# Expert weights of layers two and three in 8 KB runs, read back by every fourth column

### What is the reference?

```python
h = relu(einsum('bsd,edo->ebso', x, w1) + b1[:, None, None, :])
h = relu(einsum('ebso,eop->ebsp', h, w2) + b2[:, None, None, :])
y = relu(einsum('ebso,eop->ebsp', h, w3) + b3[:, None, None, :])
v = einsum('ebso,bse->eo', y, w_tok)
out = einsum('bse,eo->bso', ind, v)
```

### What does the change do?

Layers 2 and 3 take their weights as layer 1 does, in 8 KB runs: partition p holds rows 4p to 4p+3. For the inputs of these layers to match, layers 1 and 2 must write feature 4j+m to partition j of group m: their output group m takes weight columns m, m+4, m+8, and so on. Layer 3 keeps its contiguous columns. The biases of layers 1 and 2 are turned once more in that order into a new tile at the front, and the picking of the bias columns is split in two.

```diff
+        BF = sb("bias_by_four", [P, C, 2 * E])
...
+                    def turn_by_four(u):
+                        for c in range(C):
+                            mm = nc.tensor.transpose(bank(u)[:, c * NROWS:(c + 1) * NROWS], rows[:, c:D:C],
+                                                     ident[0:NROWS, 0:NROWS])
+                        return mm
...
-        expert_w = [first_w] + [g[f"L0_ffn_w{i}"].rearrange("e (c p) o -> p e c o", p=P) for i in (2, 3)]
+        expert_w = [first_w] + [g[f"L0_ffn_w{i}"].rearrange("e (p c) o -> p e c o", c=C) for i in (2, 3)]
...
-                first_bias = ROWS["L0_ffn_b1"]
                 for c in range(C):
-                    of_expert = BT[:, c, first_bias:first_bias + NL * E].rearrange("p (l e) -> p l e", e=E)
-                    step(nc.vector.tensor_tensor(picked[:], mine[:].unsqueeze(2).to_broadcast([P, MT, NL, E]),
-                                                 of_expert.unsqueeze(1).to_broadcast([P, MT, NL, E]), ALU.mult))
+                    for of_expert, l0, l1 in ((BF[:, c, :], 0, 2), (BT[:, c, B1 + 2 * E:B1 + 3 * E], 2, NL)):
+                        step(nc.vector.tensor_tensor(
+                            picked[:, :, l0:l1, :], mine[:].unsqueeze(2).to_broadcast([P, MT, l1 - l0, E]),
+                            of_expert.rearrange("p (l e) -> p l e", e=E).unsqueeze(1).to_broadcast([P, MT, l1 - l0, E]),
+                            ALU.mult))
                     step(nc.vector.tensor_reduce(bsel[:, c], picked[:], AX.X, ALU.add))
...
-                            mm = nc.tensor.matmul(acc(n)[:, m, :], w[:, n % SLOTS, k, m * P:(m + 1) * P],
+                            columns = slice(m, D, C) if l < NL - 1 else slice(m * P, (m + 1) * P)
+                            mm = nc.tensor.matmul(acc(n)[:, m, :], w[:, n % SLOTS, k, columns],
                                                   rhs, start=k == 0, stop=k == C - 1,
                                                   skip_group_check=True)
```

More of the change, by code:

```diff
@@ L566, in program @@
         BV = ROWS["L0_attn_bv"]
+        B1 = ROWS["L0_ffn_b1"]
         HALF_TURN = [(i + HD // 2) % HD for i in range(HD)]
-        FRONT = ([("x", b) for b in range(BS)] + [("bias", 0), ("bv", 0)] + [("wq", c) for c in range(C)]
+        FRONT = ([("x", b) for b in range(BS)] + [("bias", 0), ("by4", 0), ("bv", 0)] + [("wq", c) for c in range(C)]
                  + [("rope", 0), ("x", 4), ("rope", 1), ("x", 5), ("rope", 2), ("x", 6), ("x", 7), ("rope", 3)]
@@ L578, in front_stage @@
             at = {u: n for n, u in enumerate(turns)}
-            single = ("bias", "bv_out")
+            single = ("bias", "by4", "bv_out")
             LOWS = [sum(u[0] not in single for u in turns[:n + 1]) for n in range(len(turns))]
@@ L597, in view @@
                     return bank(u)[:, 0:C * NROWS]
+                if u[0] == "by4":
+                    return bank(u)[:, 0:C * NROWS].rearrange("p (c r) -> p c r", c=C)[:, :, B1:B1 + 2 * E]
                 if u[0] == "bv":
@@ L606, in target @@
                     return BT[:, :, :].rearrange("p c r -> p (c r)")
+                if u[0] == "by4":
+                    return BF[:, :, :]
                 if u[0] == "bv":
@@ L690, in _ @@
                             kept(pe, turns[at[u] - 4])
-                        {"x": turn_x, "bias": turn_bias, "bv": turn_bv, "bv_out": project_bv}.get(u[0], turn_weight_chunk)(
+                        {"x": turn_x, "bias": turn_bias, "by4": turn_by_four, "bv": turn_bv, "bv_out": project_bv}.get(u[0], turn_weight_chunk)(
                             u).then_inc(turned, 1)
```

### What does the profiler show before the change?

One profiled execution on the slowest core, in us unless ns is written; L12 is line 12 of the kernel. 1 busy time (PEld: TensorE's weight loads), 2 busy tenths in 40 slices (PEclk: granted clock), 3 DMA queues, 4 the chain that ended last, 5 costly groups with the idle time before them and its releaser, 6 DMA issues. The chain is left out here.

```text
span 996.2 us, 19309 instructions
## 1 busy us (share of the span) xinstructions
PE 920.9 (92%) x7627; PEld 740.7 (74%) x7627; DVE 455.6 (46%) x1034; ACT 331.8 (33%) x846; POOL 249.7 (25%) x306
## 2 busy tenths in 40 slices
PE   5999999989998979999999989999888899999994
PEld 5977776666775634579999989987765578999532
DVE  3973454224443548012323343245367631656576
ACT  3422323235553124111221222234286621121374
POOL 5451111022555207000000000004074403000265
PEclk9999999989999979999999999997979998999996
DMA  9993000245631907249999999920040032981001
GB/s 256 381 349 115 2 2 2 100 157 195 240 126 69 337 1 261 54 149 314 296 302 345 309 323 336 349 71 5 18 140 3 2 120 99 306 269 43 1 17 50
DMA packets 84937, 162.27 MB, mean 163 GB/s; under 512 B 16611, under 2 KB 28404, under 8 KB 80240
## 3 DMA queue, kind: packets, MB, share of 16 engines
q1 hardware_dynamic: 82528, 156.80, 48.1%
q0 software_dynamic: 2320, 4.25, 1.4%
HBM read 129.05 MB, written 31.97 MB: 162 GB/s over the span
## 5 line engine op out<-in xcount | busy, mean ns | idle before, releaser
L2106 PE MATMUL ps<-ffn_h,ffn_w 128*128 128x128 f32 x1280 | 147.3, 275 | 2.0 <-DMA ffn_w<-in_L_ffn_w_dram 1.9
L2106 PEld LDWEIGHTS ps<-ffn_h,ffn_w 128*128 128x128 f32 x1280 | 144.8, 192 | 2.8 <-DMA ffn_w<-in_L_ffn_w_dram 2.8
L2106 PE MATMUL ps<-ffn_xh,ffn_w 128*128 128x128 f32 x640 | 76.6, 279 | 4.0 <-DVE ffn_xh L2177 2.2
L2106 PEld LDWEIGHTS ps<-ffn_xh,ffn_w 128*128 128x128 f32 x640 | 74.7, 195 | 5.0 <-issue 2.9
L2185 DVE TENSOR_SCALAR ffn_h<-ps,tile_bias 128x128 f32<-128x128 f32 x80 | 22.5, 344 | 107.7 <-PE ps L2106 107.7
L2142 ACT ACTIVATE ffn_y<-ffn_y 128x128 f32<-128x128 f32 x80 | 23.8, 298 | 120.3 <-DVE ffn_y L2209 120.3
L2241 POOL TENSOR_TENSOR ffn_gates<-ffn_gates_raw,tile_expert 128x32 f32<-128x32 f32 x20 | 4.9, 251 | 232.7 <-DMA ffn_gates_raw<-expert_rows 166.8
L1418 POOL TENSOR_TENSOR ctx_low<-shelf,ctx_high 128x1024 fp32r<-128x1024 f32 (+2 forms) x24 | 42.9, 1818 | 66.7 <-ACT ctx_high L1371 33.5
L1526 PE MATMUL ps<-x_qT,ctx_ct 128*128 128x100 f32 (+1 forms) x384 | 46.4, 284 | 2.3 <-PEq L137 2.0
L1526 PEld LDWEIGHTS ps<-x_qT,ctx_ct 128*128 128x128 f32 (+1 forms) x384 | 45.0, 197 | 3.7 <-issue 3.2
L2828 POOL TENSOR_TENSOR att_e<-att_e,decay 100x400 f32<-100x400 f32 x32 | 32.7, 1032 | 44.9 <-DVE att_e L2679 44.9
(11 more groups left out here) (461 smaller groups left out, 2092.3 us busy)
## 6 DMA issues: line engine op xcount, KB each, us to landing
ffn_w<-in_L_ffn_w_dram SPq DMA_DIRECT2D x60, 1024.0 KB, 9.2
shelf<-in_ctx_dram SPq DMA_DIRECT2D x12, 1280.0 KB
expert_rows<-nothing SPq DMA_DIRECT2D x1, 14820.0 KB, 49.5
context_turned<-ctx_ct SPq DMA_DIRECT2D x8, 1444.0 KB, 7.1
ctx_ct<-context_turned SPq DMA_DIRECT2D x8, 1444.0 KB, 12.0
ctx_lent<-in_ctx_dram SPq DMA_DIRECT2D x4, 1280.0 KB
x_wo<-in_L_xattn_Wo_dram SPq DMA_DIRECT2D x1, 2048.0 KB, 8.2
x_wv<-in_L_xattn_Wv_dram SPq DMA_DIRECT2D x1, 2048.0 KB, 12.9
```

The costliest lines, as they stand in the source:

```text
L2106: mm = nc.tensor.matmul(acc(n)[:, m, :], w[:, n % SLOTS, k, m * P:(m + 1) * P], rhs, start=k == 0, stop=k == C - 1, skip_group_check=True)
```

### How long did it take before?

| | |
|---|---|
| times of three runs | 987.32, 995.39, 994.3 us (median 994.3) |
| profiled execution, span | 996.2 us |
| TensorE matmul busy | 920.9 us (92%) |
| TensorE weight load busy | 740.7 us (74%) |
| VectorE / ScalarE / GpSimd busy | 46% / 33% / 25% |
| expert stage (first to last matmul of L2106) | 438.3 to 662.9 us |
| weight DMAs of the expert stage | 60 of 1024 KB, 9.2 us median from issue to landing |

### Did it help?

Slower: a run takes 15.7% more time than it did.

The kernel after the change takes 1147.99 us (median of 4 runs, 1147.27 to 1148.8) against 992.5 us before (median of 4). The ratio is 1.1572 with a 95% interval of 1.1536 to 1.1607: about 155 us slower.

What follows compares the result with a forecast made beforehand. The prediction took TensorE to bound the kernel where the change acts. From 994 us it took 5 us of returned waits and added 1 us of extra work, giving 990 us, with a range of 984 to 1125 us.

Steps and rivals of the forecast that it cites:

- What bounds the stage: Expert stage: TensorE is the limit, without a gap from 520 to 560 us, 0.110 us a pair of matmul and weight load.
- matmuls that move 100 columns: Expert stage: 288 matmuls at 0.115 us each, as with 128 columns, so loads set the pace and nothing hides a slower one.
- What the 8 KB runs return: Expert stage: 40 of 60 loads get longer runs; at most 8.5 us of TensorE waits return, 5 us counted.
- the 4 us net of the forecast: Whole kernel: 5 us returned in the expert stage less 1 us of added work, 994 to 990 us.
- Whether a strided load is slower: Expert stage: 1280 of 1920 weight loads read every fourth fp32 value; the trace could not decide whether they take longer.
- the slow case: Expert stage: strided loads take twice as long, 141 us more, some 1125 us; chance 0.38 of slower by over 1%.
- the case without a penalty: Expert stage: strided weight loads cost no more than contiguous ones, 990 us; chance 0.37 of a time within 1%.
- VectorE's transpose of the gathered rows: Sign from VectorE's 16-byte reads: 1.09 us for 512 columns against 0.31 us for 128 unstrided, speaking against a penalty.
- The price of the slow case: Expert stage: 1280 loads at 0.11 us more, 141 us, less 8 us of waits, some 1125 us.
- 8 us of vanished waits: Expert stage: TensorE's waits for weights vanish if strided loads take twice as long, so 8 us come off.
- its added work at the front: Four transposes and an eviction at the front, four short VectorE operations before the expert stage: 1 us together.

### Why was the prediction wrong?

The main cause is the strided weight load. With the stride alone put into the kernel before, and its 2 KB runs kept, the kernel took 1147.4 us, as much as with the whole change (1148.0 us); with the whole change but contiguous columns it took 992.4 us, where the kernel before took 994.8 us on the same chip. In the expert stage a weight load of 128 fp32 columns that reads every fourth value took TensorE 0.236 us of busy time (150.9 us for the 640 loads of layer 1) in place of 0.117 us, or 0.233 in place of 0.112 us from the start of one load to the next, and 1280 loads are strided: the expert stage is 373.5 us long with the stride and 219.9 us without it, 153.6 us or 0.120 us a load.

Step by step:

- **What bounds the stage: right.** The prediction took TensorE as the limit and its weight loads as what sets the pace, because matmuls that move 100 columns came as slowly (0.115 us) as those that move 128. The runs bear this out: the cost of the slower load came through in full, with no gap on TensorE from 520 to 560 us and a DMA share down from 1.08 to 0.6.
- **What the 8 KB runs return: right within the noise.** With the runs and contiguous columns the waits of TensorE for weights fell from 3.7 us (and 4.8 us of its loads) to 0.3 and 0.4 us, and the stage became 4.7 us shorter in one trace of each (5 us forecast). The whole kernel was 2.4 us faster, with an interval of 0.4 to 5.7 us that holds the 4 us net of the forecast.
- **Whether a strided load is slower: wrong, and this step failed.** The prediction saw the slow case and put 1125 us on it, but took the case without a penalty as the likelier, because VectorE's transpose of the gathered rows reads at the same 16 bytes and takes 1.09 us for 512 values against 0.31 us for 128 without that stride. That comparison could not show the penalty. It was misread a little: 2.1 ns a value with the stride against 2.4 ns without is less, not "hardly more", and the 128 values without it are four values read 32 times each, no contiguous row. Above all, 2.1 ns a value is slower than the strided weight load itself (0.236 us for 128 is 1.8 ns); a reader that took a value every 2 ns at best says nothing about one that took a value every 0.9 ns (0.112 us for 128). Another engine at half the pace was taken as evidence for TensorE.
- **The price of the slow case: too small.** It was set at 0.110 us more for each load, 141 us, and 8 us of vanished waits were taken off from the 994 us. Measured are 0.120 us a load, 153.6 us, on a kernel of 992.4 us without the stride: 992.4 + 153.6 = 1146 us, which is the time within 2 us. So the loads were taken 13 us too cheap, and where 8 us of waits were taken off, the kernel with longer runs and contiguous columns was only 2.4 us faster, its added work at the front included. The range ended on the estimate of the slow case itself, 1125 us, with no room above it, and therefore missed.

How the cost depends on the stride: against contiguous columns, in one trace each, the stage grew by 7 us with every second column (8 bytes), 80 us with every third (12 bytes) and 154 us with every fourth (16 bytes), or 0.006, 0.062 and 0.120 us a load. Values 8 bytes apart still stand in pairs within 16 bytes, of values 12 bytes apart four lie in three such stretches, and values 16 bytes apart stand alone. Counting at least two reads' time for each stretch gives factors of 1, 1.5 and 2. Measured from start to start, on the 0.112 us of a contiguous load, are 0.118, 0.174 and 0.233 us: 1.05, 1.55 and 2.08. The Trainium skill has a rule in this direction on its page "Advanced Engine Details and Errata", section "SBUF Cachelines": lines of 16 bytes, of which at least two hits are needed to absorb the access latency. The loads of the expert stage agree with it, except for a small extra over the count at each stride (0.05 to 0.08 of a load), which stays unexplained. Counting two reads' time is a reading of these three strides, not a mechanism that a run isolated.

Not every strided weight load paid. At the front the changed kernel turns the biases twice, with four transposes on TensorE each time. Their weight loads take 128 fp32 columns of 33 partitions, first contiguous (L663), then every fourth (L669; start us, busy us):

```profile
11.63 0.50 PEld L663 LDWEIGHTS ps<-ident,bo_rows 33*128 33x128 f32 x4 [0.25 <-DVE xT_lo L751]
12.02 0.58 PEld L669 LDWEIGHTS ps<-ident,bo_rows 33*128 33x128 f32 x4
```

The strided four start 0.120 us apart (0.58 us less the 0.22 us of the last, in three steps), the last contiguous ones 0.107 us: 0.013 us more, and not 0.121 us. So the stride alone doesn't make the full cost. Whether the 33 partitions in place of 128 or the transpose in place of a product spares these loads was not tried.

The strides were measured here with fp32 loads of 128 columns only; whether a matmul that moves more columns hides the slower load was not tried.

That transfers landing in the weight slots disturb the reads was ruled out as the cause: after the last weights had landed, at a DMA share of 0.02, strided loads of the changed kernel still started 0.233 us apart and contiguous ones 0.112 us, as they did under the transfers.

### What carries over to other kernels?

Before trading the layout of a transfer for a stride in a weight load, ask which of the two sets the pace: here the longer runs could return at most the 8.5 us that TensorE waited for weights, while the stride touched 1280 loads that nothing hid. That matmuls came no faster with 100 columns than with 128 (0.115 us each) was a true sign here that the weight load is the pace; the reads of such fp32 loads over 128 partitions should stay contiguous, or keep at least two values to each 16 bytes (8 bytes apart cost 0.006 us a load, 16 bytes 0.120 us). Evidence on a stride from another engine counts only if that engine reads at least as fast.

### What did the runs show that was not expected?

- With TensorE slowed, so that the DMA share was about 0.6, the median from issue to landing of a 1 MB weight matrix was 5.0 us after the change and 5.5 us with the stride alone and 2 KB runs; with TensorE at its old pace it was 9.2 us before and 8.8 us with 8 KB runs and contiguous columns. The landing time hung on how full the queues were far more than on the length of the runs.
- A stride of two columns (8 bytes) slowed a load by 0.006 us: small, but 7 us over 1280 loads, more than the longer runs returned (4.7 us of the stage).
- The stride of four columns (16 bytes) cost the four weight loads of the second bias turn 0.013 us each, a ninth of what it cost a load of the expert stage.
